# Attention stage: normalised rows written once and read back with a scale, output and gate biases as selector products, a reordered end

## The chip, the cores and the metric

The kernel runs on one core of a Trainium2 chip. The metric is the device time of one execution in microseconds (us). Of the kernel before there are three runs: median 2335.93 us, from 2334.31 to 2337.22.

## The reference

A macaron block on 4096 tokens of width 256: a mixture FFN, then attention with a mixture of experts, then the same FFN again. The change lies in the attention alone. Cut to what matters (x is what the first FFN hands on, and the block normalises its rows first):

```python
q = phi(apply_rope(heads(x @ Wq + bq)));  k = phi(apply_rope(heads(x @ Wk + bk)))
v = heads(x @ Wv + bv);                   g = heads(sigmoid(x @ Wg + bg))
# over chunks of 64 tokens, state S and Z of each head carried along:
S = S + k^T v;  Z = Z + sum(k);  out = g * (q S) / (q Z + 1e-6)
y = norm(x) + out @ Wo + bo               # norm: layer norm of the rows
total = x + y;  h = y / sqrt(mean(y * y)) # h goes to the router and to the experts
logits = h @ (norm2_scale * router_W)
```

The projections take rms-normalised rows of norm(x). Since both norms scale the same centred row, the kernel has them as two scales of it: rs 0 = var^-0.5 for the projection's input, rs 1 = (var + eps)^-0.5 for norm(x).

## The kernel before, in words

Function `attention` (line 1464) works on 32 tiles of 128 rows; two sequences of 16 tiles each are taken in turn. Each engine has a list of steps with a lag, and `rounds` (L1548) writes it out: in round n, step (lag, f) does f(n - lag), in the order of the list. So a tile passes through the engines over 12 rounds, there is no loop at run time, and the list alone sets each engine's order.

What a round n holds, by engine:

- TensorE, in this order: `score` of tile n-12 (router product, L1668), `turn_q` n-6 (L1713), `project_o` n-8 (output product, 2 x 3 matmuls of 256 columns, L1767), `numerators` n-7 (L1746), `chunks` n-5 (state update, L1723), `project_qk` n-3 (a selector product that puts the bias rows into PSUM, L1700, then 2 x 3 matmuls of 512 columns), `turn_o` n-7 (L1759), `turn_h` n-11 (L1660), `turn_a` n-2 (L1678), `project_vg` n-3 (L1703, six matmuls of 512 columns: v and the gate). Products are in three parts, high x high, high x low, low x high (L146 to L148).
- ScalarE: `keep_score` (L1869, copies the logits out), `copy_qt`, `exp_rot`, `copy_qk`, `copy_ot`, `copy_ht` (L1862), `split_at`, `norm` (L1795), `sum_squares` (L1846), `normalise_h` n-10 (L1853), `values` (tanh of the gate, L1816).
- VectorE: `stats_of_pair`, `add_out` n-8 (L1987), `divide` n-7 (L1960: four instructions), `state1`, `state0`, `feature`, `rotate`, `split_o`, `split_low`, `add_vg_bias` (L1926: one addition for the gate g, one for v1).
- GpSimd: `row_roots` n-10 (L1640, in pairs of tiles), `roots` (L1597), `residual` n-8 (L1636), `add_bo` n-2 (L1612), `rotate` n-3 (L1618).
- SyncE: `store_total` n-8, `store_h` n-10 (L1582).

`norm` writes two arrays per tile, x2_all (norm(x), L1800) and a (the projection's input, ring of 2, L1801); `add_bo` adds the output bias to x2_all; `add_out` adds the product from PSUM. The rows are then squared, rooted and normalised into h, and h is turned, copied and multiplied by the router. `weights_low`, `round_bias` and `bias_low` (L1998) prepare weights and bias rows before round 3. The stage ends in a barrier of all engines; behind it VectorE makes the lists of rows for the experts.

Of the kernel before, what the change touches and what calls it, by code (L numbers as in the profile page):

```python
# [15 lines left out]
P = 128  # L16
# [13 lines left out]
T = N // P  # L30
# [1433 lines left out]
def attention(nc, tag, x_in, acc, w, consts, norm2, cst, rb, logits, h_rows, spare, last):  # L1464
# [13 lines left out]
    KEPT, H_RING, PHI_RING = 5, 4, 3  # L1478
    LOADS = [(0, 1), (1, 4), (4, 8), (8, 12), (12, Q)]
    with Scope(nc, tag) as s:  # L1480
# [5 lines left out]
        bias, bias_rows = s.sb("bias", [P, 4 * D]), s.sb("bias_rows", [P, 2 * D], F32R)  # L1486
        pick_f, pick = s.sb("pick_f", [P, P]), s.sb("pick", [P, P], F32R)
        bo, rope = s.sb("bo", [P, D]), s.sb("rope", [P, Q, 4, DK // 2])
# [3 lines left out]
        h, ht = s.sb("h", [P, H_RING, D]), s.sb("ht", [P, 2, K, P])  # L1492
# [4 lines left out]
        a = s.sb("a", [P, 2, D])  # L1497
# [4 lines left out]
        tanh, g = s.sb("tanh", [P, KEPT, D]), s.sb("g", [P, 2, D])  # L1502
# [5 lines left out]
        ps_ah, ps_qs = s.ps("ps_ah", (P, 2, K * P)), s.ps("ps_qs", (P, K * P + MOE_E))  # L1508
        ps_a, ps_h = ps_ah[:, 0], ps_ah[:, 1]
        ps_qt, ps_score = ps_qs[:, 0:K * P].rearrange("p (k c) -> p k c", k=K), ps_qs[:, K * P:]  # L1510
# [10 lines left out]
        (stats_done, stat_done, rs_done, a_done, xtb_done, a_turned, at_hi_done, at_done, qk_done, qk_copied, rot_a_done,  # L1521
# [3 lines left out]
                "stats_done", "stat_done", "rs_done", "a_done", "xtb_done", "a_turned", "at_hi_done", "at_done",  # L1525
# [3 lines left out]
        own_den, own_div, own_var, own_pow, own_ones, own_mean = (  # L1529
            s.sem(n) for n in ("own_den", "own_div", "own_var", "own_pow", "own_ones", "own_mean"))  # L1530
        root2_done, h_done, h_turned, ht_done, score_done, score_kept, router_done, spare_out = (
            s.sem(n) for n in ("root2_done", "h_done", "h_turned", "ht_done", "score_done", "score_kept", "router_done",
                               "spare_out"))
        h_out = [s.sem(f"h_out{u}") for u in range(H_RING)]
        block = s.enter_context(nc.Block(no_gpsimd_drain=True))
        N_CONST, N_LATE = 5, 4
# [11 lines left out]
        def rounds(steps, after=None):  # L1548

            for n in range(T + max(lag for lag, _ in steps)):  # L1550
                if after and n == after[0]:
                    after[1]()
                for lag, step in steps:
                    if 0 <= n - lag < T:
                        step(n - lag)

        @block.sync
        def _(sp):
# [10 lines left out]
            for dst, src in ((rope[:].rearrange("p q c j -> p q (c j)"), w["rope"]),  # L1569
                             (bo[:], w["bo"].to_broadcast([P, D])),  # L1570
                             (mask[:], consts[:, C_MASK:C_MASK + HW]), (wo[:], w["wo"])):
                sp.dma_start(dst, src).then_inc(const_in, 16)
# [19 lines left out]
        def _(pool):  # L1592
# [18 lines left out]

            def add_bo(r):  # L1612
                if r == 0:
                    pool.wait_ge(const_in, 16 * N_CONST)
                pool.wait_ge(a_done, r + 1)
                pool.tensor_tensor(x2_all[:, tile(r)], x2_all[:, tile(r)], bo[:], ALU.add).then_inc(xtb_done, 1)

            def rotate(r):  # L1618
# [3 lines left out]
                dst = rot_b[:, u].rearrange("p (h c j) -> p h c j", c=2, j=DK // 2)  # L1622
                pool.wait_ge(qk_copied, r + 1)
# [16 lines left out]
            def row_roots(r):  # L1640

                if r % 2 == 0:
# [3 lines left out]
                    pool.wait_ge(own_mean, r // 2 + 1)  # L1646
                    pool.tensor_tensor(root2[:, pair], root2[:, pair], neg_half[:, 0], ALU.pow).then_inc(root2_done, 1)

            rounds([(10, row_roots), (0, roots), (8, residual), (2, add_bo), (3, rotate)])

        @block.tensor
        def _(pe):
# [7 lines left out]
            def turn_h(r):  # L1660
                pe.wait_ge(h_done, r + 1)
                pe.wait_ge(at_done, min(r + 9, T))
                pe.wait_ge(ht_done, r)
                for k in range(K):
                    ins = pe.transpose(ps_ah[:, 1, k * P:(k + 1) * P], h[:, r % H_RING, k * P:(k + 1) * P], ident[:])
                ins.then_inc(h_turned, 1)

            def score(r):  # L1668
                if r == 0:
                    pe.wait_ge(router_done, K)  # L1670
                pe.wait_ge(ht_done, r + 1)
                pe.wait_ge(qt_done, min(r + 6, T))
                pe.wait_ge(score_kept, r)
                for k in range(K):
                    ins = pe.matmul(ps_score, ht[:, r % 2, k, :], router[:, k, :], start=(k == 0), stop=(k == K - 1))
                ins.then_inc(score_done, 1)

            def turn_a(r):  # L1678
# [3 lines left out]
                for k in range(K):  # L1682
                    ins = pe.transpose(ps_ah[:, 0, k * P:(k + 1) * P], a[:, r % 2, k * P:(k + 1) * P], ident[:])
                ins.then_inc(a_turned, 1)

            def project(r, ps, cols, done):
                for k in range(K):
                    ins = product(pe, ps[:], [x[:, r % 2, k * P:(k + 1) * P] for x in (at_hi, at_lo)],
                                  [x[:, k, cols] for x in (w_hi, w_lo)], k == 0 and cols is VG, k == K - 1)
                ins.then_inc(done, 1)  # L1690

            def project_qk(r):
# [7 lines left out]
                pe.matmul(ps_qk[:], pick[:], bias_rows[:], start=True, stop=False, skip_group_check=True)  # L1700
                project(r, ps_qk, QK, qk_done)

            def project_vg(r):  # L1703
                if r >= 1:
                    pe.wait_ge(v1_done, r)
                project(r, ps_vg, VG, vg_done)
# [6 lines left out]
            def turn_q(r):  # L1713
# [3 lines left out]
                if r >= 7:  # L1717
                    pe.wait_ge(score_kept, r - 6)
# [48 lines left out]
            def project_o(r):  # L1767
                pe.wait_ge(ot_done, r + 1)
                if r == 0:
                    pe.wait_ge(wo_lo_done, 1)  # L1770
                for k in range(K):
                    ins = product(pe, ps_o[:, 1, :], [x[:, r % 2, k * P:(k + 1) * P] for x in (ot_hi, ot_lo)],
                                  [x[:, k, :] for x in (wo_hi, wo_lo)], k == 0, k == K - 1)
                ins.then_inc(wo_done, 1)

            rounds([(12, score), (6, turn_q), (8, project_o), (7, numerators), (5, chunks), (6, last_chunk), (3, project_qk),
                    (7, turn_o), (11, turn_h), (2, turn_a), (3, project_vg)])

        @block.scalar
        def _(act):  # L1780
# [4 lines left out]
            act.dma_start(bias[:], w["qkvg_b"].to_broadcast([P, 4 * D])).then_inc(bias_in, 16)  # L1785
# [5 lines left out]
            def round_bias():  # L1791
                act.wait_ge(bias_in, 16)
                act.copy(bias_rows[:], bias[:, QK]).then_inc(rows_rounded, 1)

            def norm(r):  # L1795
                u, q = r % 2, r % 4
                act.wait_ge(rs_done, r // 2 + 1)
                if r >= 2:
                    act.wait_ge(a_turned, r - 1)
                act.activation(x2_all[:, tile(r)], x_all[:, tile(r)], ACT.Identity, bias=shift[:, q, 1:2], scale=rs[:, q, 1:2])  # L1800
                act.activation(a[:, u], x_all[:, tile(r)], ACT.Identity, bias=shift[:, q, 0:1], scale=rs[:, q, 0:1]  # L1801
                               ).then_inc(a_done, 1)

            def split_at(r):
# [3 lines left out]
                act.copy(at_hi[:, r % 2], ps_a).then_inc(at_hi_done, 1)  # L1808

# [6 lines left out]
            def values(r):  # L1816
                u = r % 2
# [3 lines left out]
                act.activation(tanh[:, r % KEPT], g[:, u], ACT.Tanh, scale=0.5).then_inc(tanh_done, 1)  # L1821
# [31 lines left out]
            def normalise_h(r):  # L1853
                u = r % H_RING
                act.wait_ge(root2_done, r // 2 + 1)
                if r >= H_RING:
                    act.wait_ge(h_out[u], 16 * (r // H_RING))
                    act.wait_ge(h_turned, r - H_RING + 1)
# [3 lines left out]
            def copy_ht(r):  # L1862
                act.wait_ge(h_turned, r + 1)
                act.wait_ge(a_turned, min(r + 10, T))
                if r >= 2:
                    act.wait_ge(score_done, r - 1)
                act.copy(ht[:, r % 2].rearrange("p k c -> p (k c)"), ps_h).then_inc(ht_done, 1)

            def keep_score(r):  # L1869
                act.wait_ge(score_done, r + 1)  # L1870
                act.wait_ge(q_turned, min(r + 7, T))
                act.copy(logits[:, tile(r), :], ps_score).then_inc(score_kept, 1)
# [246 lines left out]
```

## Time and profile before

| What | Value |
|---|---|
| median of three runs | 2335.93 us |
| profiled execution, its span | 2335.6 us |
| busy share TensorE / VectorE / ScalarE / GpSimd | 94% / 72% / 38% / 38% |
| attention, first transpose to the barrier | 788.2 to 1027.2 us |
| first and last full round of `project_qk` | starts at 791.2 and at 989.7 us |
| stage behind, first product of the experts' rows | 1055.0 us |

Shares are of the whole span and mix stages. The attention is a tenth of it and is read through windows and the timeline of that stage. A busy TensorE is modelled from start to end of pipelined matmuls, so the distance between two starts is the cost of a matmul, not its duration. PEclk is the granted TensorE clock: 1.00 is 2.4 GHz, 0.50 is 1.2 GHz.

### The profile page before, as it was taken

The page shows a single profiled execution, that of the slowest core. Times are in us where ns is not written, and L with a number is a line of the kernel's source. Part 1 is how long each engine was busy: PE and PEld are TensorE (multiplying, and loading weights), DVE is VectorE, ACT ScalarE, POOL GpSimd, SP SyncE. Part 2 cuts the span into 40 slices and gives each one's busy share as a digit, 9 for nine tenths or more (in the row PEclk, how much of TensorE's full clock was granted, in tenths as well). Part 3 has the DMA queues.
Part 4 walks back from the last instruction along what each step waited for, and adds up shares of the span by engine and source line. Part 5 has one row for each costly group of instructions (what it writes and reads, how often), then busy time and mean ns, then how long its engine had stood idle before and what let it go on. Part 6 is the DMA issues. An engine that isn't in the chain of part 4 may idle for free. (4 is left out here: it accounts for less than half of the span.)

```text
span 2335.6 us, 37942 instructions
## 1 busy us (share of the span) xinstructions
PE 2202.8 (94%) x13660; PEld 1936.2 (83%) x13660; DVE 1673.6 (72%) x3549; ACT 894.7 (38%) x1667; POOL 876.4 (38%) x893
## 2 busy tenths in 40 slices
PE   7998999999999699957999999979998999999998
PEld 5887888888888578846999999967887888888888
DVE  6775777777777588855766666656766777777776
ACT  5222333333333477722333333334222333333332
POOL 4211233233332588823434444443202332332332
PEclk9998999999999799968999999989998999999999
DMA  5003455454453411122333444352014444444452
GB/s 184 28 28 122 114 128 136 113 136 130 112 143 82 130 55 44 42 67 72 76 74 84 85 84 84 64 130 87 28 55 124 126 115 136 128 127 122 128 136 47
DMA packets 154106, 228.04 MB, mean 98 GB/s; under 512 B 33344, under 2 KB 104512, under 8 KB 153920
## 3 DMA queue, kind: packets, MB, share of 16 engines
q1 hardware_dynamic: 103664, 158.42, 21.7%
q0 software_dynamic: 39936, 55.93, 13.9%
q10 hardware_dynamic: 10320, 11.27, 1.4%
q8 instruction: 110, 1.80, 0.3%
q14 instruction: 76, 0.62, 0.1%
HBM read 171.16 MB, written 54.39 MB: 97 GB/s over the span
## 5 line engine op out<-in xcount | busy, mean ns | idle before, releaser
L1237 ACT ACTIVATE me_act_f<-me_in,me_bias 128x512 f32<-128x512 f32 (+1 forms) x192 | 119.2, 621 | 293.9 <-PE me_in L148 293.7
L1237 ACT ACTIVATE f1e_silu<-f1e_in,f1e_bias 128x512 f32<-128x512 f32 (+1 forms) x136 | 90.3, 664 | 341.1 <-PE f1e_in L148 292.9
L1237 ACT ACTIVATE f2e_silu<-f2e_in,f2e_bias 128x512 f32<-128x512 f32 (+1 forms) x136 | 90.3, 664 | 341.0 <-PE f2e_in L148 293.5
L146 PE MATMUL f2e_in<-f2e_xt_hi,f2e_w_hi 128*128 128x512 f32 (+1 forms) x544 | 208.5, 383 | 3.7 <-DVE f2e_xt_lo L1297 2.0
L146 PE MATMUL f1e_in<-f1e_xt_hi,f1e_w_hi 128*128 128x512 f32 (+1 forms) x544 | 208.5, 383 | 3.6 <-DVE f1e_xt_lo L1297 2.0
L148 PE MATMUL f1e_in<-f1e_xt_hi,f1e_w_lo 128*128 128x512 f32 (+1 forms) x544 | 207.9, 382 | 0.0
L148 PE MATMUL f2e_in<-f2e_xt_hi,f2e_w_lo 128*128 128x512 f32 (+1 forms) x544 | 207.7, 382 | 0.0
L147 PE MATMUL f1e_in<-f1e_xt_lo,f1e_w_hi 128*128 128x512 f32 (+1 forms) x544 | 207.4, 381 | 0.0
L147 PE MATMUL f2e_in<-f2e_xt_lo,f2e_w_hi 128*128 128x512 f32 (+1 forms) x544 | 207.1, 381 | 0.0
L146 PE MATMUL me_down<-me_w_hi,me_act_hi 128*128 128x256 f32 x640 | 184.1, 288 | 0.0
L147 PE MATMUL me_down<-me_w_lo,me_act_hi 128*128 128x256 f32 x640 | 180.2, 282 | 0.0
L148 PE MATMUL me_down<-me_w_hi,me_act_lo 128*128 128x256 f32 x640 | 179.9, 281 | 0.0
L1335 DVE SCALAR_TENSOR_TENSOR f1e_act_f<-f1e_in,f1e_bias,f1e_silu 128x512 f32<-128x512 f32 (+1 forms) x136 | 97.8, 719 | 107.5 <-ACT f1e_silu L1237 82.0
L1335 DVE SCALAR_TENSOR_TENSOR f2e_act_f<-f2e_in,f2e_bias,f2e_silu 128x512 f32<-128x512 f32 (+1 forms) x136 | 97.7, 718 | 107.3 <-ACT f2e_silu L1237 82.3
L1338 DVE CAST me_act_hi<-me_act_f 128x512 fp32r<-128x512 f32 (+1 forms) x192 | 74.0, 385 | 124.4 <-ACT me_act_f L1237 116.3
L1074 POOL DMA_INDIRECT after_moe<-me_out,me_sid x78 | 128.6, 1649 | 84.7 <-DVE me_out L1351 63.2
L1074 POOL DMA_INDIRECT after_ffn<-f1e_out,f1e_sid x62 | 98.9, 1595 | 145.8 <-DVE f1e_out L1351 131.8
L1074 POOL DMA_INDIRECT out<-f2e_out,f2e_sid x62 | 98.9, 1595 | 145.6 <-DVE f2e_out L1351 131.5
L146 PE MATMUL f2e_down<-f2e_w_hi,f2e_act_hi 128*128 128x256 f32 x512 | 147.3, 288 | 0.8 <-DVE f2e_act_lo L1339 0.5
L146 PE MATMUL f1e_down<-f1e_w_hi,f1e_act_hi 128*128 128x256 f32 x512 | 147.3, 288 | 0.8 <-DVE f1e_act_lo L1339 0.5
L146 PE MATMUL me_in<-me_xt_hi,me_w_hi 128*128 128x512 f32 (+1 forms) x384 | 138.7, 361 | 7.5 <-DVE me_act_lo L1339 5.6
L148 PE MATMUL f1e_down<-f1e_w_hi,f1e_act_lo 128*128 128x256 f32 x512 | 144.2, 282 | 0.0
(461 smaller groups left out, 6985.5 us busy)
## 6 DMA issues: line engine op xcount, KB each, us to landing
f_raw<-in_ffn_w SPq DMA_DIRECT2D x256, 384.0 KB, 3.6
m_raw<-in_moe_w SPq DMA_DIRECT2D x64, 256.0 KB, 2.9
f1s_x_all<-in_x SPq DMA_DIRECT2D x8, 512.0 KB, 7.8
after_ffn<-f1s_out SPq DMA_DIRECT2D x8, 512.0 KB, 2.9
after_moe<-ma_x_all SPq DMA_DIRECT2D x32, 128.0 KB, 1.7
m_h<-ma_h SPq DMA_DIRECT2D x32, 128.0 KB, 1.7
f2s_x_all<-after_moe SPq DMA_DIRECT2D x8, 512.0 KB, 6.4
out<-f2s_out SPq DMA_DIRECT2D x8, 512.0 KB, 2.9
```

The costliest lines, as they stand in the source:

```text
L146: pe.matmul(out, lh, rh, start=first, stop=False, skip_group_check=True)
L147: pe.matmul(out, lh, rl, start=False, stop=False, skip_group_check=True)
L148: return pe.matmul(out, ll, rh, start=False, stop=last, skip_group_check=True)
L1074: pool.indirect_dma_start(out=acc, out_offset=bass.IndirectOffsetOnAxis(ap=sid[:, j:j + 1], axis=0), in_=out_tile(e, b, j), in_offset=None ...
L1237: act.activation(dst[:, st % 2, 0:n], ps_in[st % 2][0][:, 0:n], func, bias=bias[:, b, f:f + 1]).then_inc(silu_done, 1)
L1335: own.step(dve.scalar_tensor_tensor(act_n, ps_in[st % 2][1][:, 0:n], bias[:, b, F_T + f:F_T + f + 1], silu[:, st % 2, 0:n], ALU.add, ALU.m ...
L1338: own.step(dve.tensor_copy(hi_n, act_n))
```

## The change

Four things:

1. `norm` writes only a, now in a ring of 10 tiles. GpSimd makes ln_scale = var x rs0 x rs1 per row with two small multiplications per pair of tiles. `add_out` becomes one scaled addition: a x ln_scale + PSUM.
2. The output bias and the gate bias enter PSUM by a selector product of 256 columns each, ahead of `project_o` and `project_vg`. `add_bo` and the addition for g are gone; tanh reads PSUM, and `project_vg` waits for it. The bias load moves from SyncE's to ScalarE's queue, and the added bias rows are rounded in rounds 2 and 3.
3. The rows are turned before they are normalised: `turn_x2` (lag 8) turns x2_all, `score` (lag 9) multiplies it by the router into one of three places, and `keep_score` (lag 11) applies the row's scale as it copies. Before: lags 11, 12, 12.
4. From round 35 on TensorE's list has `numerators` ahead of `project_o`, and VectorE's list is short; the last two tiles have their roots one by one.

```diff
-    KEPT, H_RING, PHI_RING = 5, 4, 3
+    KEPT, H_RING, PHI_RING, SCORE_RING, A_KEPT = 5, 4, 3, 3, 10
...
-                for lag, step in steps:
+                for lag, step in drain if drain and n >= T + 3 else steps:
...
+                    pool.tensor_tensor(part_ln[:, pair], mv[:, pair, 1], rs[:, pair, 0], ALU.mult).then_inc(own_ln, 1)
+                    pool.wait_ge(own_ln, r // 2 + 1)
+                    pool.tensor_tensor(ln_scale[:, r:r + 2], part_ln[:, pair], rs[:, pair, 1], ALU.mult
+                                       ).then_inc(ln_done, 1)
-            def add_bo(r):
...
-                pool.tensor_tensor(x2_all[:, tile(r)], x2_all[:, tile(r)], bo[:], ALU.add).then_inc(xtb_done, 1)
...
+                if r >= T - 2:
+                    pool.wait_ge(sum_done, r + 1)
+                    one = slice(tile(r), tile(r) + 1)
...
-            def turn_h(r):
-                pe.wait_ge(h_done, r + 1)
+            def turn_x2(r):
+                pe.wait_ge(x2_done, r + 1)
...
             def project_vg(r):
...
+                    pe.wait_ge(tanh_done, r)
+                pe.matmul(ps_vg[:, D:], pick[:], bias_rows[:, BIAS_G], start=True, stop=False, skip_group_check=True)
                 project(r, ps_vg, VG, vg_done)
...
+                pe.matmul(ps_o[:, 1, :], pick[:], bias_rows[:, BIAS_O], start=True, stop=False, skip_group_check=True)
...
-            rounds([(12, score), (6, turn_q), (8, project_o), (7, numerators), (5, chunks), (6, last_chunk), (3, project_qk),
-                    (7, turn_o), (11, turn_h), (2, turn_a), (3, project_vg)])
+            rounds([(9, score), (6, turn_q), (8, project_o), (7, numerators), (5, chunks), (6, last_chunk), (3, project_qk),
+                    (7, turn_o), (8, turn_x2), (2, turn_a), (3, project_vg)],
+                   drain=[(9, score), (6, turn_q), (7, numerators), (8, project_o), (5, chunks), (6, last_chunk),
+                          (7, turn_o), (8, turn_x2)])
...
-                act.activation(x2_all[:, tile(r)], x_all[:, tile(r)], ACT.Identity, bias=shift[:, q, 1:2], scale=rs[:, q, 1:2])
...
-                act.activation(tanh[:, r % KEPT], g[:, u], ACT.Tanh, scale=0.5).then_inc(tanh_done, 1)
+                act.activation(tanh[:, r % KEPT], ps_vg[:, D:], ACT.Tanh, scale=0.5).then_inc(tanh_done, 1)
...
+                act.activation(logits[:, tile(r), :], ps_score[r % SCORE_RING], ACT.Copy, scale=root2[:, tile(r):tile(r) + 1]
+                               ).then_inc(score_kept, 1)
...
-                dve.tensor_tensor(g[:, u], ps_vg[:, D:2 * D], bias[:, 3 * D:4 * D], ALU.add)
...
-                dve.tensor_tensor(x2_all[:, tile(r)], ps_o[:, 1, :], x2_all[:, tile(r)], ALU.add).then_inc(x2_done, 1)
+                dve.scalar_tensor_tensor(x2_all[:, tile(r)], a[:, r % A_KEPT], ln_scale[:, r:r + 1], ps_o[:, 1, :], ALU.mult,
+                                         ALU.add).then_inc(x2_done, 1)
...
-            rounds([(12, keep_score), (6, copy_qt), (4, exp_rot), (3, copy_qk), (7, copy_ot), (11, copy_ht),
+            rounds([(11, keep_score), (6, copy_qt), (4, exp_rot), (3, copy_qk), (7, copy_ot), (8, copy_x2t),
```

## Rows read from the trace of the kernel before

**Rows 1.** Windows: stretch, its length, busy time (instructions) by engine, clock, DMA.
```profile
850.00:900.00 50.00, 50.00 (x369) 41.90 (x368) 43.33 (x118) 39.17 (x112) 44.11 (x63) 1.00 0.16 54
```

**Rows 2.** Timeline of TensorE, one middle round: start, length, instruction [idle before <-releaser].
```profile
901.33 0.38 PE L1665 MATMUL ma_ps_ah<-ma_ident,ma_h 128*128 128x128 f32 x2
901.54 0.38 PE L1683 MATMUL ma_ps_ah<-ma_ident,ma_a 128*128 128x128 f32 x2
...
903.16 0.51 PE L1675 MATMUL ma_ps_qs<-ma_router,ma_ht 128*128 128x8 f32 x4
903.52 0.41 PE L1720 MATMUL ma_ps_qs<-ma_ident,ma_phi 128*128 128x128 f32 x2
903.69 0.37 PE L146 MATMUL ma_ps_o<-ma_wo_hi,ma_ot_hi 128*128 128x256 f32 x1
903.89 0.28 PE L147 MATMUL ma_ps_o<-ma_wo_lo,ma_ot_hi 128*128 128x256 f32 x1
904.01 0.28 PE L148 MATMUL ma_ps_o<-ma_wo_hi,ma_ot_lo 128*128 128x256 f32 x1
...
904.57 0.69 PE L1755 MATMUL ma_ps_num<-ma_state,ma_qt 128*64 128x136 f32 x8
...
905.85 0.50 PE L1700 MATMUL ma_ps_qk<-ma_bias_rows,ma_pick 128*128 128x512 f32 x1
...
910.14 0.37 PE L146 MATMUL ma_ps_o<-ma_wo_hi,ma_ot_hi 128*128 128x256 f32 x1
```

**Rows 3.** Groups by line: busy and mean ns of one | idle before.
```profile
L1616 POOL TENSOR_TENSOR ma_x_all<-ma_x_all,ma_bo 128x256 f32<-128x256 f32 x32 | 26.3, 824 | 0.0
...
L1933 DVE TENSOR_TENSOR ma_g<-ma_ps_vg,ma_bias 128x256 f32<-128x256 f32 x32 | 13.5, 421 | 2.4 <-PE ma_ps_vg L148 1.2
```

**Rows 4.** Waits of TensorE, 785 to 1060 us: in total, times, longest.
```profile
PE ma_ps_o L146 <- DVE ma_ot_lo L1985: 2.5, 1, 2.5
...
PE ma_state L1710 <- DVE ma_phi L1944: 1.3, 1, 1.3
```

**Rows 5.** Timeline of ScalarE at the stage's start.
```profile
787.00 0.60 ACT L1800 ACTIVATE ma_x_all<-ma_x_all,ma_shift,ma_rs 128x256 f32<-128x256 f32 x1 [2.56 <-POOL ma_shift L1609]
```

**Rows 6.** Timeline of TensorE, rounds 35 and 36 and the start of 37.
```profile
993.28 0.51 PE L1675 MATMUL ma_ps_qs<-ma_router,ma_ht 128*128 128x8 f32 x4
...
996.87 0.44 PE L1764 MATMUL ma_ps_o<-ma_ident,ma_o 128*128 128x128 f32 x2 [0.83 <-DVE ma_o L1977]
...
998.05 0.82 PE L1675 MATMUL ma_ps_qs<-ma_router,ma_ht 128*128 128x8 f32 x4 [0.52 <-ACT ma_ht L1867]
...
1004.44 0.61 PE L1675 MATMUL ma_ps_qs<-ma_router,ma_ht 128*128 128x8 f32 x4 [0.52 <-ACT ma_ht L1867]
```

**Rows 7.** Timeline of VectorE: a division of the end, first and last instruction.
```profile
995.44 0.17 DVE L1967 TENSOR_SCALAR ma_den<-ma_ps_num 128x16 f32<-128x16 f32 x1 [0.22 <-PE ma_ps_num L1755]
...
996.39 0.42 DVE L1977 TENSOR_TENSOR ma_o<-ma_ps_num,ma_div 128x256 f32<-128x256 f32 x1
```

**Rows 8.** Windows of TensorE alone: length, busy, clock, DMA share, GB/s.
```profile
995.30:997.30 2.00, 1.17 (x14) 1.00 0.21 68
...
999.30:1001.30 2.00, 2.00 (x13) 0.50 0.19 66
```

**Rows 9.** Timeline behind the last tile's addition, all engines.
```profile
1018.51 0.42 DVE L1990 TENSOR_TENSOR ma_x_all<-ma_ps_o,ma_x_all 128x256 f32<-128x256 f32 x1 [2.56 <-PE ma_ps_o L148]
...
1020.11 0.72 POOL L1647 TENSOR_TENSOR ma_root<-ma_root,ma_neg_half 128x2 f32<-128x2 f32 x1
...
1023.22 0.51 ACT L1859 ACTIVATE ma_h<-ma_x_all,ma_root 128x256 f32<-128x256 f32 x1
...
1026.44 0.17 ACT L1872 COPY m_logits<-ma_ps_qs 128x8 f32<-128x8 f32 x1 [1.11 <-PE ma_ps_qs L1675]
1027.21 0.20 POOL L834 MEMSET me_ones<- 128x128 bf16 x1 [6.39 <-POOLq L1480]
```

**Rows 10.** The page, DMA issues: KB each, us from issue to landing.
```profile
m_h<-ma_h SPq DMA_DIRECT2D x32, 128.0 KB, 1.7
```

More of the change, by code:

```diff
@@ L1501, in attention @@
         phi = s.sb("phi", [P, PHI_RING, 2 * D])
-        tanh, g = s.sb("tanh", [P, KEPT, D]), s.sb("g", [P, 2, D])
+        tanh = s.sb("tanh", [P, KEPT, D])
         v1 = s.sb("v1", [P, PHI_RING, 2, HW])
@@ L1546, in loaded, with rounds @@
             return x_in_s[i][r % 2]
-        def rounds(steps, after=None):
+        def rounds(steps, after=None, drain=None):
             for n in range(T + max(lag for lag, _ in steps)):
@@ L1645, in row_roots @@
                     pool.tensor_scalar(root2[:, pair], sums[:, pair], 1.0 / D, None, ALU.mult).then_inc(own_mean, 1)
-                    pool.wait_ge(own_mean, r // 2 + 1)
+                    pool.wait_ge(own_mean, roots_of_rows(r))
                     pool.tensor_tensor(root2[:, pair], root2[:, pair], neg_half[:, 0], ALU.pow).then_inc(root2_done, 1)
-            rounds([(10, row_roots), (0, roots), (8, residual), (2, add_bo), (3, rotate)])
+            rounds([(10, row_roots), (0, roots), (8, residual), (3, rotate)])
         @block.tensor
@@ L1688, in project @@
                     ins = product(pe, ps[:], [x[:, r % 2, k * P:(k + 1) * P] for x in (at_hi, at_lo)],
-                                  [x[:, k, cols] for x in (w_hi, w_lo)], k == 0 and cols is VG, k == K - 1)
+                                  [x[:, k, cols] for x in (w_hi, w_lo)], False, k == K - 1)
                 ins.then_inc(done, 1)
@@ L1808, in split_at @@
                 act.copy(at_hi[:, r % 2], ps_a).then_inc(at_hi_done, 1)
+                if r == 0:
+                    act.copy(bias_rows[:, 2 * D:], bias[:, 3 * D:]).then_inc(rows_rounded, 1)
             def copy_qk(r):
@@ L1996, in scale_router, with bias_low @@
                                       ).then_inc(router_done, 1)
-            def bias_low():
-                dve.wait_ge(rows_rounded, 1)
-                dve.tensor_tensor(bias_rows[CHUNK:], bias[CHUNK:, QK], as_f32(bias_rows[CHUNK:]), ALU.subtract
+            def bias_low(part):
+                dve.wait_ge(rows_rounded, part)
+                rows, of = (QK, QK) if part == 1 else (slice(2 * D, 4 * D), slice(3 * D, 5 * D))
+                dve.tensor_tensor(bias_rows[CHUNK:, rows], bias[CHUNK:, of], as_f32(bias_rows[CHUNK:, rows]), ALU.subtract
                                   ).then_inc(bias_done, 1)
```

122 lines of the change are left out of this document (65 added, 57 removed).

## The prediction

> **What bounds it now.** I read the page's engine shares first (the table above has them): TensorE is busy for 94% of the span, so whatever adds matmuls can cost, and only a stage's own waits say where something can be won. Then windows over the attention. In its middle TensorE is busy for all of 50 us at clock 1.00, while VectorE has 43.3, ScalarE 39.2 and GpSimd 44.1 us of work [rows 1]. Then TensorE's timeline: equal steps of successive rounds lie 910.14 - 903.69 = 6.45 us apart, with no idle time between them [rows 2]. Rounds 8 to 34 are therefore bound by TensorE, and there work taken from another engine gives nothing while work given to TensorE costs its full distance between starts. Two places are different. In rounds 3 to 8, while the pipeline fills, TensorE waits 1.3 us for phi and 2.5 us for the split of the first output tile [rows 4]. And from round 35 (993.28 us) the projections are over: TensorE waits 0.83 us for a division and 0.52 us for a copied transpose in each of the first rounds [rows 6]. From 993.28 to the next stage's first instruction at 1027.21 [rows 9] there are 33.9 us. Only in this end can the change win much.
>
> **Selector products (cost).** The trace shows a matmul of 256 columns behind the transposes: the first start is 0.20 us from the second, the second 0.12 from the third [rows 2]. The extra 0.08 is paid by the first product behind fp32 transposes, whichever it is, so a selector put first takes it over and the six behind it become 0.08 cheaper together. Each selector thus adds 0.12 us, two per round 0.24 (0.235 before rounding). In rounds 8 to 34 there are 27 of each: 54 x 0.12 = 6.4 us. Bounds: 54 x 0.11 = 5.9 and, if each also paid the 0.08, 54 x 0.20 = 10.8; I take the low part because the neighbours' distances are of the same shape and type. For the few rounds at the lower clock I add 0.1: 6.5 us. (The Trainium skill, TensorE: Matmul & The Clock Gate, section Back-to-back issue gap, gives 262 cycles for 256 columns; with that the 54 would be 5.9 us instead of 6.4. The row is the larger.)
>
> **The gate selectors of rounds 3 to 7** fall before the two waits of the fill. The chain there runs over GpSimd, ScalarE and VectorE, which lose work: `add_bo` (0.82 us a tile on GpSimd) goes and two multiplications on two columns per pair come, about 0.55 us with their wait; the gate addition goes (0.42 us a tile on VectorE) [rows 3]. At the very start `norm` writes a first: x2_all's 0.6 us instruction, which delays a by 0.5 us, stood ahead of it [rows 5], but the loads of the next rows hold VectorE's split behind it, so of this half a microsecond only a part shows. I take -0.5 us for start and fill together (bounds -1.0, if `norm`'s 0.5 and as much of the others' work come through, and +0.4, if three gate selectors do). The bias load's move between queues carries the same bytes; its rounding (one copy and one subtraction of 512 columns) is in rounds 2 and 3, where both engines wait for TensorE. If that cover failed it would be 0.6 us.
>
> **Scores earlier (cost in the middle).** `score` takes 903.52 - 903.16 = 0.36 us and a pair of transposes 901.54 - 901.33 = 0.21 us [rows 2]. With lags 9 and 8 in place of 12 and 11, three of each move from behind round 34, where TensorE has waits, into rounds 8 to 11, where it has none: 3 x 0.57 = 1.7 us. The same three are gone from the end, counted below.
>
> **What is taken off ScalarE, VectorE and GpSimd in rounds 8 to 34** counts as nothing: TensorE covers it. The new waits there are met: tanh stood behind one more addition and ran while TensorE did the output product; the next round's `project_qk` and the transposes still lie between it and the next `project_vg`, and nothing but `project_vg` stands behind that wait. `turn_x2` of tile n-8 in round n has the middle round's `project_qk` between the addition and itself. The scaled addition reads one SBUF and one PSUM operand as the plain one did; I take the same 0.42 us [rows 9], with up to twice that when GpSimd works beside it; only the end would feel this.
>
> **The end, up to the last tile's addition (gain).** Before: 1018.93 - 993.28 = 25.65 us [rows 6, 9], with rounds such as 1004.44 - 998.05 = 6.39 us. Its cycle was numerators, division, `turn_o`, split, and only then `project_o` and the next numerators. Now `project_o` runs while VectorE divides. TensorE's own work in such a round at the full clock is 905.85 - 903.16 = 2.69 us (score, turn_q, project_o, numerators, chunks) [rows 2], plus two pairs of transposes 0.42, plus one selector 0.12: 3.2 us; with the 0.52 us for the copied transpose [rows 6] 3.8 us. The other cycle is score 0.36, turn_q 0.17, numerators 0.69 [rows 2], division from 995.44 to the end of its last instruction, 996.81, 1.37 [rows 7], transposes 0.7, the copy's 0.52: again 3.8 us. So four rounds (35 to 38) come to about 15.4 us and the last (score, `project_o`, addition) to 0.36 + 1.0 + 0.45 = 1.8 us: 17.2 us at the full clock. In round 38 TensorE has two gaps of about 0.6 and 0.5 us. A stretch busy for only 1.17 of 2.00 us was followed in this trace by the clock 0.50 [rows 8], so I put the last score and `project_o` at the lower clock, 1.4 us more: 18.6 us. Gain 25.65 - 18.6 = 7.0 us.
>
> **Behind the last addition (gain).** Before: from 1018.93 to 1027.21, 8.3 us, set by four turns and scores in single file up to the last copy at 1026.61 [rows 9]. Now only one turn and one score are left, and another chain is last: GpSimd's residual (to 0.8 us behind the addition), root of tile 30 (1.0: the power of 0.72 [rows 9] and a scaling ahead of it), root of tile 31 (1.0), normalising (0.6 with its start), its store from 3.5 to 5.25 us (landing 1.7 us after issue [rows 10]), then the same 0.6 us for the barrier: 5.9 us. Gain 2.4 us (bounds 1.4, if the last store lands a microsecond later, and 2.9).
>
> **Sum.** 6.5 + 1.7 - 0.5 - 7.0 - 2.4 = -1.7 us. The profiled span of 2335.6 would become 2333.9; the median lies 0.3 above the span, so I forecast 2334.2 us. The stages on either side have the same instructions and shift as they are.
>
> **Rivals.**
> (a) The end loses the clock. TensorE's work of a short round would be twice 3.2, with the copy's wait 6.9 us and no better than the old 6.39; rounds 35 to 39 become about 25.5 us as before and the 7.0 us are not won: +5.3 us, 2341.2. It decides from the point where gaps in the first short rounds bring the clock to 0.50. For it: in the old end the clock was at 0.50 for whole stretches [rows 8], and the new rounds hold more small matmuls. Against it: gaps of some 0.5 in 3.8 us are much fewer than 0.83 + 0.52 in 4.8. In between (clock lost in half of the rounds) the net is about +1.8, 2337.7. The Trainium skill (TensorE: Matmul & The Clock Gate, section Part 4: PE-mode transpose) says that transposes do not count as busy for the clock in the same way; that speaks for this rival, as three of seven steps in a short round are transposes.
> (b) A wait in the middle. If `project_vg` behind tanh or `turn_x2` behind the scaled addition came late by 0.2 us in each of 27 rounds, 5.4 us more: +3.7, 2339.6. Against it: a whole `project_qk` lies inside each of the two.
> (c) More is won: the fill's wait of 2.5 us shrinks, and with it the low clock behind it, and the end keeps its clock throughout: 6.4 + 1.7 - 3.0 - 8.4 - 2.6 = -5.9 us, 2330.0.
> (d) The change does nothing in the end, since something else (the stores, GpSimd's roots) holds the last rounds at their old length: 6.5 + 1.7 - 0.5 = +7.7, 2343.6. Nothing in the rows shows such a hold.
>
> **How the numbers follow.** Forecast 0.60; (a) in full 0.10 and in part 0.13; (b) 0.06; (c) 0.07; (d) 0.04. A measurement of this kernel can tell about 0.2%, 4.7 us, from no change. Faster by more than that: (c) and the forecast's edge, 0.10. Slower: (a) in full, (d), some of (b) and a little of the part case, 0.20. Within: 0.70. The range reaches from 2331.0 (all of the end's 8.4 us at the full clock and a larger gain of the fill) to 2340.0 (part case and (b)).
>
> **What would show it.** A middle round of 6.69 us where 6.45 stood, with TensorE still without idle time; rounds 9 and 10 longer by 0.57 too; the first output product at about 819.4 us; the last addition about 18.6 us behind the last gate product, with the clock at 1.00 in rounds 35 to 37; 5.9 us from there to the next stage, with the last store's landing the last event. The forecast is wrong if a middle round is over 6.75 us, or if the clock reads 0.50 from round 36 on.

## The result and the profile after

The changed kernel takes 2341.2 us in the median of 22 runs; the kernel before takes 2335.05 us in 22 runs beside them. The ratio is 1.0019 [1.0014, 1.0025], that is 4.4 us [3.3, 5.8] more; the two medians as they stand lie 6.15 us apart. Forecast were 2334.2 us and 1.7 us less, with a range up to 2340.0. The change costs time where it was forecast to bring a little.

The page of the kernel after: span, then busy us (share of the span) xinstructions.

```profile
span 2339.4 us, 38031 instructions
...
PE 2206.5 (94%) x13724; PEld 1941.4 (83%) x13724; DVE 1663.4 (71%) x3518; ACT 882.6 (38%) x1636; POOL 858.5 (37%) x895
```

Windows of the kernel after, the stretch of [rows 1]: busy us (instructions) of PE, PEld, DVE, ACT, POOL, then clock, DMA share, GB/s.

```profile
850.00:900.00 50.00, 50.00 (x368) 41.78 (x367) 38.84 (x105) 33.40 (x94) 38.57 (x62) 1.00 0.13 43
```

VectorE, ScalarE and GpSimd lost 4.5, 5.8 and 5.5 us of work in these 50 us, and TensorE is still busy for all of them. The middle remains TensorE's.

The stage can be cut at six instructions that exist in both kernels. In the kernel after they are these (groups of a tile for the first: duration min/median/max, then first and last start; timelines of TensorE, VectorE and GpSimd for the others):

```profile
L1904 DVE MEMSET ma_zeros<- x1: 285/285/285, 774.1 to 774.1; 128x272 f32 x1
...
823.98 0.79 PE L1713 MATMUL ma_ps_qk<-ma_bias_rows,ma_pick 128*128 128x512 f32 x1
...
999.65 0.50 PE L1713 MATMUL ma_ps_qk<-ma_bias_rows,ma_pick 128*128 128x512 f32 x1
...
1003.35 0.51 PE L1687 MATMUL ma_ps_qs<-ma_router,ma_x2t 128*128 128x8 f32 x4
...
1024.62 0.48 DVE L2009 SCALAR_TENSOR_TENSOR ma_x_all<-ma_a,ma_ln_scale,ma_ps_o 128x256 f32<-128x256 f32 x1 [2.78 <-PE ma_ps_o L148]
...
1030.95 0.20 POOL L834 MEMSET me_ones<- 128x128 bf16 x1 [3.34 <-POOLq L1481]
```

They are the stage's first MEMSET, the q and k bias selectors of rounds 8 and 34, the first router product of round 35, the last tile's addition (its end counts) and the next stage's first MEMSET. The table gives the distances in us, worked out so from the timeline of each profiled execution; "round" is a middle round, the mean over 17 of them from round 12 on.

| Kernel | start to 8 | 8 to 34 | to round 35 | 35 to last addition | behind it | sum | round |
|---|---|---|---|---|---|---|---|
| before | 51.1 | 166.6 | 3.6 | 25.7 | 8.3 | 255.1 | 6.454 |
| before, second | 51.3 | 166.1 | 3.6 | 24.2 | 8.3 | 253.4 | 6.454 |
| before, third | 50.9 | 166.5 | 3.6 | 23.6 | 8.3 | 252.8 | 6.454 |
| after | 49.9 | 175.7 | 3.7 | 21.8 | 5.9 | 256.9 | 6.734 |
| after, second | 49.6 | 176.0 | 3.7 | 21.7 | 5.9 | 256.8 | 6.731 |
| after, third | 49.8 | 176.2 | 3.7 | 20.2 | 5.4 | 255.2 | 6.734 |
| e1_no_selectors | 49.5 | 170.1 | 3.6 | 20.1 | 5.9 | 249.0 | 6.504 |
| e2_old_end_order | 49.7 | 176.2 | 3.7 | 26.0 | 5.9 | 261.4 | 6.734 |
| e3_selectors_alone | 51.5 | 172.5 | 3.7 | 24.6 | 8.3 | 260.5 | 6.700 |
| e5_end_alone | 51.1 | 169.4 | 3.6 | 20.0 | 5.9 | 249.9 | 6.504 |
| e6_free_bank | 50.1 | 175.8 | 3.7 | 18.9 | 5.4 | 253.9 | 6.733 |
| e7_end_further | 50.9 | 169.4 | 5.3 | 14.0 | 5.4 | 245.0 | 6.504 |
| e11_ring_memory | 51.1 | 166.3 | 3.6 | 23.9 | 8.3 | 253.0 | 6.454 |
| e12_placed_as_before | 49.6 | 174.6 | 3.7 | 22.6 | 5.9 | 256.3 | 6.687 |

Means of three profiles: 253.8 us before, 256.3 after, +2.5. Where it went: start and fill -1.3, rounds 8 to 34 +9.5, the step to round 35 +0.15, the end up to the last addition -3.3, behind it -2.6. The first MEMSET itself starts anywhere from 769.9 to 775.0 us in these executions, though all instructions ahead of it are the same; three executions of the kernel before alone spread from 772.1 to 774.1. It is left out by counting from it.

A middle round of the kernel after (timeline of TensorE), which answers to [rows 2]:

```profile
903.09 0.37 PE L1786 MATMUL ma_ps_o<-ma_bias_rows,ma_pick 128*128 128x256 f32 x1
903.29 0.28 PE L146 MATMUL ma_ps_o<-ma_wo_hi,ma_ot_hi 128*128 128x256 f32 x1
903.41 0.28 PE L147 MATMUL ma_ps_o<-ma_wo_lo,ma_ot_hi 128*128 128x256 f32 x1
...
905.72 0.39 PE L146 MATMUL ma_ps_qk<-ma_w_hi,ma_at_hi 128*128 128x512 f32 x1
...
907.12 0.38 PE L1779 MATMUL ma_ps_o<-ma_ident,ma_o 128*128 128x128 f32 x2
...
907.69 0.36 PE L1722 MATMUL ma_ps_vg<-ma_bias_rows,ma_pick 128*128 128x256 f32 x1
907.89 0.39 PE L146 MATMUL ma_ps_vg<-ma_w_hi,ma_at_hi 128*128 128x512 f32 x1
...
909.82 0.37 PE L1786 MATMUL ma_ps_o<-ma_bias_rows,ma_pick 128*128 128x256 f32 x1
```

The round is 909.82 - 903.09 = 6.73 us, without an idle gap: neither the wait for tanh nor that of `turn_x2` shows. The selector starts 0.20 us ahead of the first product and the next is 0.12 behind that one, as argued.

The end, the start of round 35 and then round 36 (timeline of TensorE and VectorE), for [rows 6, 7]:

```profile
1003.71 0.42 PE L1735 MATMUL ma_ps_qs<-ma_ident,ma_phi 128*128 128x128 f32 x2
1004.06 0.69 PE L1770 MATMUL ma_ps_num<-ma_state,ma_qt 128*64 128x136 f32 x8
...
1007.87 0.61 PE L1687 MATMUL ma_ps_qs<-ma_router,ma_x2t 128*128 128x8 f32 x4 [0.52 <-ACT ma_x2t L1886]
...
1008.34 0.41 PE L1735 MATMUL ma_ps_qs<-ma_ident,ma_phi 128*128 128x128 f32 x2
...
1008.68 0.69 PE L1770 MATMUL ma_ps_num<-ma_state,ma_qt 128*64 128x136 f32 x8
...
1009.43 0.17 DVE L1986 TENSOR_SCALAR ma_den<-ma_ps_num 128x16 f32<-128x16 f32 x1 [1.17 <-PE ma_ps_num L1770]
...
1010.38 0.42 DVE L1996 TENSOR_TENSOR ma_o<-ma_ps_num,ma_div 128x256 f32<-128x256 f32 x1
1010.73 0.47 DVE L2009 SCALAR_TENSOR_TENSOR ma_x_all<-ma_a,ma_ln_scale,ma_ps_o 128x256 f32<-128x256 f32 x1
...
1011.34 0.41 PE L1779 MATMUL ma_ps_o<-ma_ident,ma_o 128*128 128x128 f32 x2 [0.28 <-DVE ma_x_all L2009]
...
1011.59 0.38 PE L1676 MATMUL ma_ps_ah<-ma_ident,ma_x_all 128*128 128x128 f32 x2
```

Round 37 starts at 1012.49, 4.62 us behind round 36. `turn_o` of this tile is let go by VectorE's addition of the tile before (L2009), not by its own division (L1996), which ended at 1010.80. The two halves of ps_o lie in one PSUM tensor, and `turn_o` waits for x2_done before it writes its half. That wait is in the kernel before too, where `project_o` came ahead of the division and the addition had long ended. The waits of TensorE from 1003 to 1026 us, in total, times, longest:

```profile
PE ma_ps_qs L1687 <- ACT ma_x2t L1886: 2.0, 4, 0.5
PE ma_ps_o L1779 <- DVE ma_x_all L2009: 1.8, 4, 0.9
```

Windows of TensorE alone over this end: length, busy, clock, DMA share, GB/s.

```profile
1003.00:1007.00 4.00, 3.71 (x35) 1.00 0.11 37
...
1015.00:1019.00 4.00, 3.19 (x27) 1.00 0.17 57
1019.00:1023.00 4.00, 2.61 (x13) 0.61 0.12 42
```

The clock holds at 2.4 GHz into the fourth short round and is at 1.2 GHz for the last product. The Trainium skill (TensorE: Matmul & The Clock Gate, section Part 4: PE-mode transpose) says that transposes do not count as busy in the same way. These rounds have transposes in three of seven steps and kept the clock at 1.00; no run here has transposes alone, so the sentence is neither borne out nor refuted.

Behind the last addition, which answers to [rows 9] (timeline; SPq is the issue of stores):

```profile
1027.04 0.57 POOL L1652 TENSOR_TENSOR ma_root<-ma_root,ma_neg_half 128x1 f32<-128x1 f32 x1
1027.08 1.90 SPq L1589 DMA_DIRECT2D m_h<-ma_h  x3
...
1028.12 0.50 ACT L1878 ACTIVATE ma_h<-ma_x_all,ma_root 128x256 f32<-128x256 f32 x1
```

From 1025.10 to 1030.95 there are 5.85 us: residual, two roots, normalising to 1028.62, and the last store.

### The profile page after: what moved, and what is told of

Read it like the earlier page. It is cut to its first block and busy times, and to the rows that moved or that the text cites. A ratio compares the mean times of both kernels' runs of the same rounds, so it can differ in the third digit from the quotient of the medians.

```text
span 2339.4 us, 38031 instructions
## 1 busy us (share of the span) xinstructions
PE 2206.5 (94%) x13724; PEld 1941.4 (83%) x13724; DVE 1663.4 (71%) x3518; ACT 882.6 (38%) x1636; POOL 858.5 (37%) x895
## 5 line engine op out<-in xcount | busy, mean ns | idle before, releaser
L147 PE MATMUL f2e_down<-f2e_w_lo,f2e_act_hi 128*128 128x256 f32 x512 | 144.3, 282 | 0.0
```

What stands on the lines that cost most here:

```text
L147: pe.matmul(out, lh, rl, start=False, stop=False, skip_group_check=True)
```

## The experiments

**The selectors away from the changed kernel.** Both selector products are left out, so the output and gate biases are missing from the result; the first product opens its PSUM group.

```diff
-                pe.matmul(ps_vg[:, D:], pick[:], bias_rows[:, BIAS_G], start=True, stop=False, skip_group_check=True)
...
-                pe.matmul(ps_o[:, 1, :], pick[:], bias_rows[:, BIAS_O], start=True, stop=False, skip_group_check=True)
```

> The changed kernel without its two new selector products; gate and output bias are left out of the computation. If the selectors cost TensorE their full distance between starts (0.28 us in a middle round), a middle round falls from 6.73 to 6.45 us and rounds 8 to 34 take 7.3 us less; the whole is 7.5 to 8 us below the changed kernel, about 0.997 to 0.9985 of the kernel before. If the middle is slower for another reason (the wait for tanh, the transposes of x2), the round stays above 6.6 us and less than 3 us come back.

Measured: 0.9986 [0.9976, 0.9997] of the kernel before, attention 249.0 us, 7.3 less than the mean of the kernel after. The middle round is 6.504 us, not the 6.454 of the kernel before: 0.230 of the 0.280 us that the round grew are the two selectors, and 0.050 are something else. Rounds 8 to 34 take 5.9 us less, not the 7.3 that were expected.

**The old order in the end.** TensorE and VectorE keep their lists to the end; all else is as changed.

```diff
-                   drain=[(9, score), (6, turn_q), (7, numerators), (8, project_o), (5, chunks), (6, last_chunk),
-                          (7, turn_o), (8, turn_x2)])
...
-                   drain=[(7, divide), (8, add_out), (6, state1), (5, state0), (4, feature), (7, split_o)])
```

> The changed kernel with the lists of rounds 0 to 34 kept to the end: TensorE's project_o ahead of numerators, VectorE's add_out ahead of divide. If the reordering is worth what was forecast, the stretch from the last gate product to the last addition grows from 21.75 us back to about 25.5 us, near 4 us more than the changed kernel. If it is worth little, because the addition now stands between division and turn_o, it grows by less than 1.5 us.

Measured: 1.0029 [1.0015, 1.0042], attention 261.4 us. The reordered end is worth 26.0 - 21.2 = 4.8 us in this one profile; the two ratios, 1.0029 and 1.0019, lie 2.3 us apart and their intervals overlap. Router products of rounds 36 and 37, then the waits of TensorE, 1000 to 1026 us:

```profile
1004.33 0.61 PE L1687 MATMUL ma_ps_qs<-ma_router,ma_x2t 128*128 128x8 f32 x4 [0.52 <-ACT ma_x2t L1884]
...
1009.34 0.70 PE L1687 MATMUL ma_ps_qs<-ma_router,ma_x2t 128*128 128x8 f32 x4 [0.52 <-ACT ma_x2t L1884]
```

```profile
PE ma_ps_o L1779 <- DVE ma_o L1994: 4.0, 4, 1.5
```

With the old order `turn_o` waits for the division, 4.0 us in four rounds; the new order puts a shorter wait of 1.8 us, for the addition, in its place. A short round at clock 1.00 is 1009.34 - 1004.33 = 5.01 us with the selector and the old order, 4.62 with the new one: 0.39 us.

**The selectors alone on the kernel before.** The two products are added ahead of `project_o` and `project_vg`. They take the first 256 of the prepared bias rows, q's. The expectation calls these zeros; in the timed inputs they are not, so this kernel adds q's biases to the gate and the output a first time and its own biases as before.

```diff
+                pe.matmul(ps_vg[:, D:], pick[:], bias_rows[:, 0:D], start=True, stop=False, skip_group_check=True)
                 project(r, ps_vg, VG, vg_done)
...
+                pe.matmul(ps_o[:, 1, :], pick[:], bias_rows[:, 0:D], start=True, stop=False, skip_group_check=True)
```

> The kernel before with one selector product of 256 columns more in each of project_vg and project_o (they add q's bias rows, which are zeros here, and the old additions stay). Theory of a bound TensorE: a middle round of 6.73 us, rounds 8 to 34 7.3 us longer, and up to 1 us more in the end: about 1.003 of the kernel before. Rival: if the neighbours' pipelining hides part of a selector, under 4 us.

Measured: 1.0037 [1.0023, 1.0052]; middle round 6.700 us, so 0.246 for the two (forecast 0.235 before rounding; the expectation's 6.73 was too high), and 172.5 - 166.4 = 6.1 us over rounds 8 to 34. Timeline of TensorE, one output product: the selector opens, the rest are 0.12 apart.

```profile
908.95 0.36 PE L1772 MATMUL ma_ps_o<-ma_bias_rows,ma_pick 128*128 128x256 f32 x1
909.15 0.28 PE L146 MATMUL ma_ps_o<-ma_wo_hi,ma_ot_hi 128*128 128x256 f32 x1
909.27 0.28 PE L147 MATMUL ma_ps_o<-ma_wo_lo,ma_ot_hi 128*128 128x256 f32 x1
```

**The changed kernel and the kernel before, further profiles.** No edit.

> The changed kernel once more, for a second profile. If the 2.0 us by which its first FFN ended later are chance of one execution, the attention alone (its first instruction on VectorE to the next stage's first on GpSimd) again takes about 256.9 us and the start of the attention lies elsewhere, within some 2 us. If they belong to the changed kernel, the attention starts at 774 us again.

> The kernel before once more, for a second profile. Its first profile (span 2335.6 us) was some 2.4 us above the median of its runs by span. If its attention takes about 255.1 us again, the attention is 1.7 us longer in the changed kernel and the rest of the measured 4.4 us lies in stages that the change does not touch; if it takes 252 to 253 us, the first profile had a slow attention and the difference lies there.

> The kernel before, once more: how far attention differs between executions of one program. Two profiled executions gave 255.1 and 253.4 us from its first MEMSET to the next stage's; a third between 252.5 and 255.5 us is expected, with middle rounds of 6.45 us and an attention start anywhere from 769.9 to 774.4 us. If its last rounds show the clock at 1.00 throughout, attention should be at the lower end.

> The changed kernel, a third time: attention 256.8 to 257.0 us as in the two profiled executions before, middle rounds of 6.73 us and short rounds of 4.5 to 4.8 us. If the mean of three lies 2 to 4 us above the mean of three of the kernel before, the loss of 4.4 us that the times show lies in attention; if it lies under 1 us above, the loss is elsewhere.

Measured: attention 256.8 and 255.2 us after, 253.4 and 252.8 us before; with the first profiles the means are 256.3 and 253.8. The second of the kernel before lies between what its expectation sets against each other, and the third after came out 1.6 us under what was expected. The piece that varies is the end (25.7, 24.2, 23.6 before; 21.8, 21.7, 20.2 after), with the clock. The third profile of the kernel before shows what the old order takes while the clock holds (timeline of TensorE, then windows of it):

```profile
999.05 0.61 PE L1675 MATMUL ma_ps_qs<-ma_router,ma_ht 128*128 128x8 f32 x4 [0.52 <-ACT ma_ht L1867]
...
1002.76 0.44 PE L1764 MATMUL ma_ps_o<-ma_ident,ma_o 128*128 128x128 f32 x2 [0.83 <-DVE ma_o L1977]
1003.93 0.61 PE L1675 MATMUL ma_ps_qs<-ma_router,ma_ht 128*128 128x8 f32 x4 [0.52 <-ACT ma_ht L1867]
```

```profile
1000.00:1004.00 4.00, 2.65 (x27) 1.00 0.19 66
1004.00:1008.00 4.00, 3.17 (x27) 1.00 0.19 64
1008.00:1012.00 4.00, 3.30 (x21) 0.69 0.11 36
```

That round is 4.88 us (no selector in it) against 4.62 in the kernel after. The 6.39 us that I read in the first profile [rows 6] was a round with part of it at the lower clock. At equal clock the changed kernel wins 0.26 us a round over the kernel before, and the new order taken alone 0.39 (e2); the rest of its gain is that the clock falls later. The third profile after kept the full clock to the last round too.

**The end without the selectors and the scaled addition.** The reordered end and the earlier scores stay; rows, additions and biases are those of the kernel before.

```diff
+                act.activation(x2_all[:, tile(r)], x_all[:, tile(r)], ACT.Identity, bias=shift[:, q, 1:2], scale=rs[:, q, 1:2])
...
+                dve.tensor_tensor(g[:, r % 2], ps_vg[:, D:], bias[:, 3 * D:4 * D], ALU.add)
...
-                pe.matmul(ps_o[:, 1, :], pick[:], bias_rows[:, BIAS_O], start=True, stop=False, skip_group_check=True)
```

> Part 3 and 4 of the change alone (rows turned ahead of normalising, scores three rounds earlier, the reordered end); the two biases and norm(x) are made as in the kernel before, with no new selector products. Whole computation. If the selectors are what the change loses, a middle round is 6.45 us, the attention takes about 249 us as without selectors (255.1 before, 256.9 changed), and the kernel is 3 to 6 us faster than before (0.9975 to 0.9987). If the added work on VectorE, ScalarE and GpSimd matters, the attention takes over 251 us.

Measured: 0.9991 [0.9982, 1.0000], attention 249.9 us. This is less than expected: parts 3 and 4 alone win 2.1 us [0, 4.2], which just reaches zero. Start and fill are 51.1 us as in the kernel before; only the versions that write the rows once have 49.5 to 50.1. Rounds 8 to 34 take 3.0 us more than in the kernel before, with a middle round of 6.504 us though no selector is in it.

**A free bank for the turned output.** In the last four rounds `turn_o` writes to ps_qk, which no projection uses any more.

```diff
+                if FREED <= r:
+                    pe.wait_ge(rot_a_done, T)
+                    pe.wait_ge(qk_copied, T)
+                    pe.wait_ge(ot_done, r)
+                elif r >= 1:
                     pe.wait_ge(x2_done, r)
```

> The changed kernel with turn_o of tiles 28 to 31 writing into the PSUM bank that the projections have left, so that it waits for the division alone and not for the addition of the tile before. If the wait on the addition is what makes the short rounds 4.6 instead of 3.8 us, turn_o starts 0.06 us behind the division and a short round falls by the 0.25 us of turn_o's own time, 1 us in four rounds; turn_x2 still has the addition ahead of it. If nothing changes, the gap before turn_o was due to something else.

Measured: one run of 2337.55 us, attention 253.9 us. The four rounds take 4.19, 4.30, 4.28 and 4.02 us in place of 4.52 to 4.75. Timeline of TensorE and VectorE, round 36 as above (the copy of x2t is now the only wait in it):

```profile
1006.48 0.61 PE L1692 MATMUL ma_ps_qs<-ma_router,ma_x2t 128*128 128x8 f32 x4 [0.47 <-ACT ma_x2t L1895]
...
1008.94 0.73 PE L1732 MATMUL ma_state<-ma_v,ma_phi 64*128 64x136 f32 x8
1008.99 0.42 DVE L2005 TENSOR_TENSOR ma_o<-ma_ps_num,ma_div 128x256 f32<-128x256 f32 x1
...
1009.60 0.44 PE L1788 MATMUL ma_ps_qk<-ma_ident,ma_o 128*128 128x128 f32 x2
```

So the wait on the addition is real and costs 0.3 us a round. It is the smaller part: 4.3 is still 0.5 above the forecast 3.8. `turn_o` now starts 0.19 us behind the end of the division (1009.41), not the expected 0.06: what it follows without a gap is the state update. The round is TensorE's own work, 3.83 us, and the 0.47 of the wait for the copy; the forecast had 3.2 for that work.

**The end taken further.** The kernel of e5 with the free bank, and in the end the router product behind `project_o`, with ScalarE's list to match, so that the copied transpose has most of a round to arrive.

```diff
-                   drain=[(9, score), (6, turn_q), (7, numerators), (8, project_o), (5, chunks), (6, last_chunk),
+                   drain=[(6, turn_q), (7, numerators), (8, project_o), (9, score), (5, chunks), (6, last_chunk),
                           (7, turn_o), (8, turn_x2)])
```

> The end alone, as the run named e5_end_alone, with turn_o in the free bank and with score behind project_o in rounds 35 on, so that neither the copied transpose nor the score stands in the cycle of numerators and division. A short round falls from 4.6 to about 3.5 us, bound by TensorE's own work; the attention takes about 245 us and the kernel is 3.5 to 4 us below the run of the end alone. If the clock falls to 0.50 in these rounds, nothing of that is seen.

Measured: 0.9976 [0.9965, 0.9986], 5.6 us less than the kernel before, the lowest ratio of all; its median is 3.7 us below that of e5, as expected; attention 245.0 us. Timeline of TensorE, rounds 35 and 36:

```profile
996.40 0.38 PE L1740 MATMUL ma_ps_qs<-ma_ident,ma_phi 128*128 128x128 f32 x2
...
998.17 0.58 PE L1694 MATMUL ma_ps_qs<-ma_router,ma_x2t 128*128 128x8 f32 x4
...
999.84 0.38 PE L1740 MATMUL ma_ps_qs<-ma_ident,ma_phi 128*128 128x128 f32 x2
...
1001.22 0.39 PE L146 MATMUL ma_ps_o<-ma_wo_hi,ma_ot_hi 128*128 128x256 f32 x1 [0.38 <-DVE ma_ot_lo L2014]
...
1003.64 0.38 PE L1740 MATMUL ma_ps_qs<-ma_ident,ma_phi 128*128 128x128 f32 x2
```

Round 35 is 999.84 - 996.40 = 3.44 us, with no wait in it: it is TensorE's own work, which the prediction put at 3.1 us without a selector. Round 36 is 3.80 us, with a wait of 0.38 for the split of the turned output. A cycle under the forecast 3.8 us could be had, but not with this order.

**The remaining 0.05 us of the middle round.** The expectations call it 0.043 and the middle round before 6.461 us; that mean took in round 11, which is 6.59 us long as the first with `score`. From round 12 on it is 6.454. First the kernel before, with the larger array of rows:

```diff
-        a = s.sb("a", [P, 2, D])
+        a = s.sb("a", [P, 10, D])
```

> The kernel before with one difference: the array of normalised rows has room for 10 tiles, of which it still uses two in turn, so that all later arrays lie elsewhere in memory. The middle round without any selector has been 6.461 us in the kernel before and 6.504 in the versions of the changed kernel without the two selectors; the 0.043 lie in the products of 512 columns, whose starts are 0.233 apart in place of 0.229. If where the arrays lie decides that, a middle round here is about 6.50 us (26 rounds: +1.1 us). If it is something the changed kernel does, or which tiles are in use, it stays at 6.46.

Measured: 6.454 us, as in the kernel before. Eight tiles more of memory ahead of the later arrays change nothing. Then the changed kernel with bias_rows, a and the row scales allocated last and gaps in their places:

```diff
-        bias, bias_rows = s.sb("bias", [P, 5 * D]), s.sb("bias_rows", [P, 4 * D], F32R)
+        bias, gap_rows = s.sb("bias", [P, 5 * D]), s.sb("gap_rows", [P, 2 * D])
...
+        bias_rows, a = s.sb("bias_rows", [P, 4 * D], F32R), s.sb("a", [P, A_KEPT, D])
```

> The changed kernel with its larger arrays (bias rows, ring of ten tiles, row scales) allocated last and gaps left in their places, so that the arrays between lie where they lay in the kernel before. If the place decides the 0.043 us, a middle round is 6.69 to 6.70 us, as with the selectors alone on the kernel before (6.700); if not, 6.73 as in the changed kernel. Attention 256.3 us less 1.1, or unchanged.

Measured: 6.687 us, where the changed kernel has 6.733, and 174.6 us over rounds 8 to 34 where it has 175.9. Timeline of TensorE, `project_qk`:

```profile
909.52 0.40 PE L146 MATMUL ma_ps_qk<-ma_w_hi,ma_at_hi 128*128 128x512 f32 x1
...
910.89 0.38 PE L1780 MATMUL ma_ps_o<-ma_ident,ma_o 128*128 128x128 f32 x2
```

From the first of six products to the next step are 1.37 us, in the kernel after 907.12 - 905.72 = 1.40. So where the arrays lie costs 1.3 us, by one profile of e12. It is not the 8 KB per partition of the ring; which of the other moved arrays does it was not tried.

## Why the prediction was wrong

Forecast and measured (means of three profiles each), in us:

| Step | forecast | measured |
|---|---|---|
| selectors, rounds 8 to 34 | +6.5 | +6.2 (e3: 6.1, and 0.15 behind round 34) |
| scores earlier | +1.7 | +2.2 (what is left of 9.5; e5: 1.7) |
| place of the arrays | not seen | +1.3 |
| start and fill | -0.5 | -1.3 |
| end up to the last addition | -7.0 | -3.3 |
| behind the last addition | -2.4 | -2.6 |
| sum | -1.7 | +2.5 |

**Selectors: right.** Their place and the covered waits came as worked out, and 0.24 us a round lies between the 0.230 of e1 and the 0.246 of e3. The middle round, forecast at 6.69, is 6.73, mostly because of the arrays' place, still under the bound of 6.75 that I had set.

**Scores earlier: right.** e5 has them without selectors and without the scaled addition; its rounds 8 to 34 are 3.0 us longer than before, of which 1.3 are the arrays' place: 1.7 us.

**The end: the step that failed.** 3.7 of the 4.2 us between -1.7 and +2.5 are here, for two reasons.

First, the length of a short round: "again 3.8 us", four of them 15.4 (four times 3.81 are 15.2). Measured are 1003.35 to 1021.86 = 18.5. The chain has the links that I named and one more. From the router product of round 36 to the next: to `turn_q` 0.47 (0.36 forecast), to numerators 0.34 (0.17), to the division 0.75 (0.69), division and then the addition to 1011.20, 1.77 (1.37 for the division alone), `turn_o`, `turn_x2` and the copied transpose 1.29 (1.22). Together 4.62 against 3.81. The addition stands between the division and `turn_o` since VectorE's new list puts `add_out` right behind `divide`, and `turn_o` must wait for it. I listed the waits of the new order engine by engine and missed that an old one, x2_done ahead of `turn_o`, turns from idle to binding when `project_o` moves. e6 shows 0.3 us a round for it.

The other links, 0.4 us together, are distances that I took from the middle and that are longer here. Router product to `turn_q` is 0.47 behind the wait for the copy; round 35 of the same profile, with no wait ahead, has 1003.71 - 1003.35 = 0.36. `turn_q` to numerators is 0.34 because of the new order and not of a wait: round 35 has 1004.06 - 1003.71 = 0.35 too, and the 0.17 were the distance from these transposes to the output product, which followed them in the old order. The last transposes ahead of the copy count with their whole 0.38 us, for which TensorE's own sum had 0.21. By that sum, too, a round of 3.8 us could not come: e6 has 3.83 us of work where it had 3.2. e7 is shorter since the router product and the copied transpose no longer stand between one division and the next.

Second, the base. I took the old end at 25.65 us from one profile; four executions of it (with e11) are 25.7, 24.2, 23.6 and 23.9, mean 24.3. The first had lost the clock in earlier rounds than the others. Against the three profiles of the table above, 24.5, it is 1.2 too long. Against these two reasons stands a little: the end of the three profiles after is 21.2 us on average and 21.75 in the first, since one of them kept the clock in its last round. 3.1 + 1.2 - 0.6 gives the 3.7.

**Start and fill** came out larger than forecast: -1.3 for -0.5. Only versions that write the rows once show it; which of the steps taken away there does it was not separated. The first output product started at 820.72 us, later than my 819.4 since the whole stage began 2.0 us later; from the first MEMSET it is 46.6 us, where the kernel before had 47.8 and the forecast 47.3. About 0.7 of it is given back in rounds 8 to 34 (e1 170.1, e5 169.4), so that -0.6 remain, near the forecast; this is also why "scores earlier" reads 2.2 above.

**The median against the span.** I put the median 0.3 us above the span. The device time of an execution is 1.8 to 2.05 us above its own span (the profiled one after: 2341.45 and 2339.4), so the profiled execution before took about 2337.5 us, some 2 us more than its median. Taking 1.7 us off the median gives the same 2334.2, so the forecast itself did not suffer; but the sign that the base was a long execution was there to be seen, and I did not follow it to the end of the attention.

**The rivals.** (a) stood for 2341.2 us, to the digit what came; that is luck, and (a) is still wrong: the clock was at 1.00 from round 35 into round 38 in all three profiles. (b) is out, no wait shows in the middle. (c) is out. (d) was nearest in kind, an end that gives less, though through the wait on the addition and longer distances, not through stores or roots.

**What stays open.** The profiles put the change at +2.5 us in attention, the runs at +4.4 [3.3, 5.8]. The three profiled executions before had spans of 2335.6, 2336.6 and 2336.6, above the 2333 that belongs to their median, so the sample of profiles is part of it. Ahead of the attention and behind it the three profiles of each kernel do not show the change slower: the mean start is 773.2 us before and 773.0 after, and from the next stage's first MEMSET to the end of the span are 1309.3 and 1308.7 us. Whether any of the remaining 2 us has another cause was not settled.

## What to carry to other kernels

When an order is changed, go through every wait of the moved steps again, also those that the old order kept idle, such as two halves of one PSUM tensor that free each other. Where a stage is bound by TensorE, a selector product in place of an addition on another engine costs its full distance every round; it pays only if something on TensorE's path gets shorter by it, and the middle here did not. Take the base of a gain from several profiled executions when the clock changes within it.

## What the hardware showed unexpectedly

- Where arrays lie in SBUF moves the distance of 512-column products: 1.37 against 1.40 us for six, 6.687 against 6.733 us a round; a shift by 8 KB per partition alone does nothing (6.454 both).
- The moment at which the clock falls in the end differs between executions of one program: before, in the second short round or after three of them; after, in the fourth or not at all.
- What a step costs depends on what stands around it: router product to `turn_q` 0.47 us behind a wait against 0.36 without one; the same transposes are 0.34 to 0.35 us ahead of the numerators, with or without a wait before them, and 0.17 ahead of the output product.
- The scaled addition of 256 columns took 0.47 to 0.48 us against 0.42 for the plain one; VectorE's scaled division (L1991) fell from a mean of 614 to 447 ns. GpSimd's lighter load is not the whole of it: without `add_bo` the mean is 447 (after) and 528 ns (e1), with it 529 (e3), 597 (e5) and 614 (before):

```profile
L2009 DVE SCALAR_TENSOR_TENSOR ma_x_all<-ma_a,ma_ln_scale,ma_ps_o 128x256 f32<-128x256 f32 x32 | 15.3, 478 | 18.4 <-PE ma_ps_o L148 18.2 <-issue 0.2
L1991 DVE SCALAR_TENSOR_TENSOR ma_div<-ma_tanh,ma_den 128x256 f32<-128x256 f32 x32 | 14.3, 447 | 1.1
```

The groups by line of VectorE, 785 to 1030 us; columns as in [rows 3].
